# Layer 0's repeated x0: VectorE reads it from SBUF, and ScalarE's copies of it into PSUM are left out

## The chip, the core and the metric

The kernel runs on one core of a Trainium2 chip. The metric is the device time of one execution in microseconds. The kernel before was timed three times; the median is 1043.97 us.

## The reference, cut to what matters

```python
B, M, D = (2048, 32, 16)            # embeddings x0: [2048, 32, 16], float32
xk = x0
for W in (W0, W1, W2):              # W0: [32, 32, 64], W1 and W2: [32, 64, 64]
    xk = relu(einsum('bmd,bhd,mhk->bkd', x0, xk, W))
    outs.append(sum(xk, axis=2))
return concatenate(outs, axis=1)    # [2048, 192]
```

Every layer multiplies x0 with the layer's input, element by element and for every pair (m, h), and contracts the products with W. Layer 0 takes x0 itself as input, so its products are symmetric in m and h, and the kernel needs only 5 of 8 rotations for it.

## The kernel before, in words

The 32768 columns (b, d) are cut into 32 pairs of two blocks of 512 columns. For a pair, SBUF holds `x0rot` (x0 repeated four times over the 128 partitions, in 8 rotations, each 1024 columns) and `x0rep` (x0 repeated four times, not rotated). A product for rotation `a` is `x0rot[:, a]` times the layer's input, repeated in the same manner over 128 partitions, and TensorE contracts it with a 128x64 slice of the weights, accumulating in PSUM. Two matmuls, one for each block, go to the upper and the lower half of the output partitions.

The products are made in chunks of two rotations (128x2048 float32). VectorE makes those called `zv`, in a ring of three buffers, and GpSimd those called `zp`, in a ring of four. The layer's input stands in three places: `xk0` (two buffers in PSUM, first half of the 64 inputs), `xk1` (PSUM, second half, for VectorE) and `half1` (SBUF, second half, for GpSimd, which reads both of its operands from SBUF). ScalarE fills all of them by copies: `fill_xk0`, `fill_half1`, `fill_xk1`. It also takes the relu of the accumulated result out of PSUM into `act_sb` (`relu`, line 488), from which VectorE sums over d (`sum_over_d`, line 374).

The work is written out by hand in periods of two pairs: a first one, 15 like ones (5 trips of 3), and an end. A period has six stages, k0 to k5, and every engine goes through them in this order:

```python
STAGES = [(0, 0), (2, -1), (0, 1), (1, 0), (1, 1), (2, 0)]   # (layer, pair of the period)
VEC_CHUNKS0 = [(0, 0), (0, 2), (0, 4)]                       # layer 0: 3 chunks of VectorE, the last one of half the size
PE_ORDER = [("v", 0), ("g", 0), ("v", 1), ("v", 2), ("g", 1), ("v", 3), ("v", 4), ("g", 2)]
```

k0 and k2 are layer 0: VectorE alone makes their three chunks (c0, c1, c2), and after c0 comes the sum of an earlier stage. The other four stages have five chunks of VectorE and three of GpSimd each. So in the order of the program GpSimd works on k1, k3, k4 and k5 only. It starts a stage when `half1` has been filled for it, and goes on while it has free buffers. `half1` of k1 is filled from the result of the previous period's k4, that of k3 from the result of k0, that of k4 from k2, and that of k5 from k3. `fill_xk0` of k4 follows from k2 as well.

Before, the layer-0 stages take the input from `xk0` too: `fill_x0` (line 544) copies `x0rep` into `xk0`, two copies of 128x512 per stage. `xk0_ready` tells VectorE that `xk0` is filled, and SyncE uses its count for the even buffer to know that `x0rep` may be loaded anew. SyncE issues all loads of the loop.

Of the kernel before, what the change touches and what calls it, by code (L numbers as in the profile page):

```python
# [21 lines left out]
Q = 4  # L22
BLK = 512
PAIRW = 2 * BLK
# [22 lines left out]
VEC_CHUNKS0 = [(0, 0), (0, 2), (0, 4)]  # L47
# [24 lines left out]
def half_of(w, k):  # L72

    return 0 if w.tc == NPERIOD else k % 2
# [57 lines left out]
def build(nc, xt, w0, w0t, w1, w2, out):  # L132
# [7 lines left out]
    with ctx:  # L140
# [221 lines left out]
        @block.vector  # L362
        def _(dve):
            nc.vector.memset(act_sb[:, 1, :], 0.0).then_inc(warm_made, 1)  # L364
            dve.wait_ge(w0_landed, 64)
            nc.vector.tensor_tensor(w0_sb[:], w0_sb[:], w0t_sb[:], ALU.add).then_inc(w0_summed, 1)  # L366

            def sum_over_d(w, k):

                layer, dp = STAGES[k]  # L370
                per, c = set_ord(w, k)
                h = half_of(w, k)
                dve.wait_ge(act_ready[h], w.n(per, c + 1))
                nc.vector.tensor_reduce(sums[:, (2 * w.tc + dp) % RING, layer, :],  # L374
                                        act_sb[:, h, :].rearrange("p (b d) -> p b d", d=D),
                                        axis=AX.X, op=ALU.add).then_inc(act_summed[h], 1)

            def turn(pair, pairs, layers):
                at = slice(pair % RING, pair % RING + pairs)
                nc.vector.transpose(rows[:, at, layers, :], sums[:, at, layers, :]).then_inc(rows_turned, 1)  # L380

            def turn_period(w):

                dve.wait_ge(act_summed[1], w.n(3, set_ord(w, 1)[1] + 1))
                dve.wait_ge(rows_free, w.n(1, 0))
                turn(2 * w.tc - 2, 2, slice(0, 3))

            def stage(w, k):
                layer, dp = STAGES[k]
                pc = 2 * w.tc + dp  # L390
                slot, times = pc % NX, pc // NX + 1
                per, c0 = set_ord(w, k)
                zo = vec_ord(w.tc, k)
                chunks = VEC_CHUNKS if layer else VEC_CHUNKS0
                for c, (s, a) in enumerate(chunks):
                    na = CH if layer else min(CH, A0 - a)
                    if c == 0:
                        dve.wait_ge(xk0_ready[half_of(w, k)], w.n(per, c0 + 1))
                    if s == 1:
                        dve.wait_ge(xk1_ready, w.n(4, big_ord(k) + 1))  # L400
                        if w.tc == 0 and k == 3:
                            dve.wait_ge(half1_ready, 1)
                    if layer < 2:
                        for g, n in loads_of(w, range(a, a + na), times):
                            dve.wait_ge(x_landed[slot][g], n)
                    z = VEC_ALL * w.tc + zo + c
                    if z >= NZV:
                        dve.wait_ge(zv_used, w.n(VEC_ALL, zo + c + 1 - NZV))
                    xk = xk1 if s else xk0[half_of(w, k)]
                    i = nc.vector.tensor_tensor(  # L410
                        zv[:, z % NZV, 0:na], x0rot[:, slot, a:a + na, :],
                        xk[:, :].unsqueeze(1).to_broadcast([128, na, PAIRW]), ALU.mult)
                    i.then_inc(zv_ready, 1)
                    if c == 0:
                        if k >= 2 and not (w.tc == 0 and k == 3):
                            sum_over_d(w, k - 2)
                        elif k < 2 and w.tc > 0 and not (w.tc == NPERIOD):
                            sum_over_d(When(w.tc - 1, w.u), k + 4)

            def first_unit(p, a):  # L420
                z = 3 * p + a // 2
                dve.wait_ge(rep_landed[p], 16 * Q)
                if a < TURNS[p]:
                    dve.wait_ge(turned, sum(TURNS[:p]) + a + 1)  # L424
                    x = turn_buf[TURN_BUF[p][a]][:, :]
                else:
                    dve.wait_ge(x_landed[p][2], 16 * Q)
                    x = x0rot[:, p, a, :]
                if a % 2 == 0 and z >= NZV:
                    dve.wait_ge(zv_used, z + 1 - NZV)  # L430
                i = nc.vector.tensor_tensor(zv[:, z % NZV, a % 2, :], x, x0rep[:, p, :], ALU.mult)  # L431
                i.then_inc(half_made if a % 2 == 0 and a < A0 - 1 else zv_ready, 1)

            def first_period():
                w = When(0)
                for a in range(A0):
                    first_unit(0, a)
                first_unit(1, 0)
                first_unit(1, 1)
                sum_over_d(w, 0)  # L440
                for a in range(2, A0):
                    first_unit(1, a)
                for k in (3, 4, 5):
                    stage(w, k)

            def period(w):
                for k in range(6):
                    stage(w, k)
                turn_period(w)

            first_period()
            with dve.Fori(0, TRIPS) as u:
                for j in range(PER_TRIP):
                    period(When(1 + j, u))
            sum_over_d(When(NPERIOD - 1), 4)
            stage(When(NPERIOD), 1)
            sum_over_d(When(NPERIOD - 1), 5)
            dve.wait_ge(act_summed[1], 3 * NPERIOD - 1)
            dve.wait_ge(rows_free, NPERIOD)
            turn(NPAIR - 2, 2, slice(0, 2))  # L460
            turn(NPAIR - 2, 1, slice(2, 3))
            sum_over_d(When(NPERIOD), 1)
            dve.wait_ge(act_summed[0], 3 * NPERIOD + 1)
            turn(NPAIR - 1, 1, slice(2, 3))
# [3 lines left out]
        def _(act):  # L468
            def relu(w, k):

                layer = STAGES[k][0]
                per, c = set_ord(w, k)
                if layer:
                    act.wait_ge(zp_used, pool_made(w, k))
                else:
                    act.wait_ge(zv_used, vec_made(w, k, len(VEC_CHUNKS0)))
                h = half_of(w, k)
                if w.u is not None or 3 * w.tc + c > 0:
                    act.wait_ge(act_summed[h], w.n(per, c))
                readers = {2: 3, 4: 4, 5: 5, 0: 1}  # L480
                if w.tc == NPERIOD:
                    readers[1] = 1
                if k in readers and (k or w.tc):
                    kr = readers[k]
                    rper, rc = set_ord(w, kr)
                    act.wait_ge(half1_ready, w.n(4, big_ord(kr) + 1))
                    act.wait_ge(xk0_ready[half_of(w, kr)], w.n(rper, rc + 1))
                nc.scalar.activation(act_sb[:, h, :], acc[h][:, :], ACT.Relu).then_inc(act_ready[h], 1)  # L488
# [44 lines left out]
                                          half1[:, o % 2, BLK * blk:BLK * blk + BLK])  # L533
                last.then_inc(xk1_ready, 1)

            def fill_x0(w, k):

                e = STAGES[k][1]
                per, c = set_ord(w, k)
                act.wait_ge(rep_landed[e], w.n(16 * Q, 16 * Q))  # L540
                kb, back = user_before(w, k)
                act.wait_ge(zv_ready, vec_made(w.back(back), kb, half0_chunks(kb)))
                for blk in range(2):
                    last = nc.scalar.copy(xk0[k % 2][:, BLK * blk:BLK * blk + BLK],  # L544
                                          x0rep[:, e, BLK * blk:BLK * blk + BLK])
                last.then_inc(xk0_ready[k % 2], 1)

            def period(w):
                before = When(w.tc - 1, w.u)
                fill_half1(w, 1)  # L550
                fill_x0(w, 0)
                fill_xk0(w, 1)
                relu(before, 5)
                fill_xk1(w, 1)
                relu(w, 0)
                fill_x0(w, 2)
                fill_half1(w, 3)
                fill_xk0(w, 3)
                fill_xk1(w, 3)
                relu(w, 1)  # L560
                rest(w)

            def first_period():

                act.wait_ge(zv_ready, len(VEC_CHUNKS0))
                act.sem_inc(xk0_ready[0], 1)
                relu(When(0), 0)
                act.wait_ge(xk1_ready, 1)
                for blk in range(2):
                    last = nc.scalar.copy(half1[:, 0, BLK * blk:BLK * blk + BLK], xk1[:, BLK * blk:BLK * blk + BLK])  # L570
                last.then_inc(half1_ready, 1)
                act.wait_ge(zv_ready, 2 * len(VEC_CHUNKS0))
                act.sem_inc(xk0_ready[0], 1)
                rest(When(0))

            def rest(w):
# [168 lines left out]
```

## Time and profile before

| | |
|---|---|
| median of 3 runs | 1043.97 us (1043.03 to 1044.12) |
| profiled execution | 1043.84 us, of which the span is 1042.0 us |
| TensorE matmul busy | 1034.3 us, 99% |
| VectorE busy | 949.2 us, 91% |
| GpSimd busy | 877.5 us, 84% |
| ScalarE busy | 764.4 us, 73% |
| granted TensorE clock | 0.999 |

The span is what the profile covers from the first to the last instruction. Busy shares are averages over the span. A wait is shown with the engine that had to wait and the instruction that ended the wait.

### The profile page before, as it was taken

Reading aid. Unit: us, or ns where it says so; the run is one execution under the profiler, and the core shown is the slowest. Engines: PE = TensorE matmul, PEld = TensorE weight load, DVE = VectorE, ACT = ScalarE, POOL = GpSimd, SP = SyncE. Lnnn points to the kernel's source line nnn. Section 1 sums busy time; section 2 is a strip of 40 time slices with the busy share of each in tenths; the row PEclk is TensorE's granted clock in tenths of the full one; section 3 lists DMA queues with packets and bytes.
Section 4 is the critical chain, followed back from the end, with each engine's and each line's share of the span. In section 5 each row is a group of like instructions: output and inputs, shape, how many; then the busy total and the mean of one; then the engine's idle time right before and its main releaser. Section 6 shows DMA issues by size and latency. Waiting matters only on the chain.

```text
span 1042.0 us, 16507 instructions
## 1 busy us (share of the span) xinstructions
PE 1034.3 (99%) x4804; PEld 346.2 (33%) x4804; DVE 949.2 (91%) x536; ACT 764.4 (73%) x1293; POOL 877.5 (84%) x211
## 2 busy tenths in 40 slices
PE   8999999999999999999999999999999999999998
PEld 3333333333333333333333333333333333333332
DVE  5899998999989989899898989999899998998986
ACT  1777768778687877878777787776877878787782
POOL 3997978789787896978969788797878979789695
PEclk9999999999999999999999999999999999999999
DMA  9999096591967839478385974928869196792500
GB/s 239 250 256 268 22 236 148 134 237 38 229 141 160 193 94 233 97 180 209 86 185 119 217 171 106 225 70 195 183 142 234 37 230 135 165 212 67 119 1 8
DMA packets 67440, 163.36 MB, mean 157 GB/s; under 512 B 27936, under 2 KB 28192, under 8 KB 67360
## 3 DMA queue, kind: packets, MB, share of 16 engines
q1 hardware_dynamic: 66304, 160.49, 66.2%
q10 hardware_dynamic: 1056, 1.84, 0.7%
q8 instruction: 46, 0.75, 0.3%
q14 instruction: 34, 0.28, 0.1%
HBM read 160.69 MB, written 9.96 MB: 164 GB/s over the span
## 4 chain that ended last, share of the span: by engine, by line
PE 98%; DVE 1%; DMA 1%; ACTq 0%; issue 0%; ACT 0%; DVEq 0%
PE acc L634 97%; PE acc L658 1%; DMA w0t_sb<-w0t 1%; PE xk L650 0%; DVE zv L431 0%; DVE zv L410 0%; PE xk L667 0%; ACTq L211 0%; DVE sums L374 0%; ACTq L591 0%; ACT act_sb L488 0%; ACTq L590 0%; ACTq L589 0%; DVE rows L380 0%; DVEq L424 0%
## 5 line engine op out<-in xcount | busy, mean ns | idle before, releaser
L345 POOL TENSOR_TENSOR zp<-x0rot,half 128x2048 f32<-128x2048 f32 x192 | 871.8, 4571 | 150.4 <-ACT half L503 134.4
L410 DVE TENSOR_TENSOR zv<-x0rot,xk 128x2048 f32<-128x2048 f32 (+1 forms) x410 | 883.0, 2202 | 73.9 <-ACT xk L503 56.3
L634 PE MATMUL acc<-zv,w_sb 128*64 128x512 f32 x3160 | 712.1, 593 | 0.6 <-DVE zv L410 0.6
L634 PEld LDWEIGHTS acc<-zv,w_sb 128*64 128x64 f32 x3160 | 226.0, 137 | 454.1 <-issue 397.7
L634 PE MATMUL acc<-zp,w_sb 128*64 128x512 f32 x1536 | 362.4, 592 | 0.0
L503 ACT COPY xk<-act_sb 32x512 f32<-32x512 f32 x504 | 292.7, 581 | 67.3 <-DVE zv L410 61.3
L503 ACT COPY half<-act_sb 32x512 f32<-32x512 f32 x504 | 310.6, 616 | 7.8 <-ACT act_sb L488 0.9
L488 ACT ACTIVATE act_sb<-acc 128x512 f32<-128x512 f32 x96 | 57.3, 597 | 179.2 <-PE acc L634 171.5
L634 PEld LDWEIGHTS acc<-zp,w_sb 128*64 128x64 f32 x1536 | 111.4, 137 | 218.2 <-issue 216.5
L532 ACT COPY xk<-half 128x512 f32<-128x512 f32 x126 | 69.8, 587 | 1.5
L374 DVE TENSOR_REDUCE sums<-act_sb 128x32 f32<-128x512 f32 x96 | 65.0, 678 | 5.5 <-ACT act_sb L488 5.5
L544 ACT COPY xk<-x0rep 128x512 f32<-128x512 f32 x60 | 33.2, 588 | 0.4
L431 DVE TENSOR_TENSOR zv<-xk,x0rep 128x1024 f32<-128x1024 f32 x9 | 10.7, 1220 | 2.9 <-PE xk L650 2.2
L488 ACT ACT_TABLE_LOAD x1 | 1.3, 1283 | 15.0 <-DVE zv L431 15.0
L658 PE MATMUL acc<-zv,w_sb 128*64 128x512 f32 x40 | 9.7, 604 | 1.0 <-DVE zv L431 1.0
L650 PE MATMUL xk<-x0rep,pick 32*128 32x512 f32 x36 | 9.8, 616 | 0.0
L366 DVE TENSOR_TENSOR w_sb<-w_sb,w0t_sb 128x320 f32<-128x320 f32 x1 | 0.5, 493 | 7.1 <-DMA w0t_sb<-w0t 7.1
L676 PE MATMUL acc<-act_sb 128*64 128x256 f32 x24 | 5.1, 608 | 1.5 <-DVE act_sb L364 1.5
L380 DVE STREAM_TRANSPOSE rows<-sums 128x192 f32<-128x192 f32 (+2 forms) x18 | 6.2, 348 | 0.1
L650 PEld LDWEIGHTS xk<-x0rep,pick 32*128 32x128 f32 x36 | 3.3, 183 | 5.2 <-issue 5.1
L658 PEld LDWEIGHTS acc<-zv,w_sb 128*64 128x64 f32 x40 | 2.5, 136 | 7.7 <-issue 6.9
L322 POOL TENSOR_SCALAR_AFFINE_SELECT pick<-pick 64x256 f32<-64x256 f32 (+1 forms) x6 | 3.1, 514 | 1.0 <-POOL pick L319 0.2
(15 smaller groups left out, 11.4 us busy)
## 6 DMA issues: line engine op xcount, KB each, us to landing
x0rot<-x_twice SPq DMA_DIRECT2D x380, 256.0 KB, 7.9
x0rot<-x_twice SPq DMA_DIRECT2D x254, 128.0 KB, 8.4
x0rep<-xt SPq DMA_DIRECT2D x126, 128.0 KB, 2.8
x_twice<-xt SPq DMA_DIRECT2D x64, 128.0 KB, 10.2
out<-rows SPq DMA_DIRECT2D x124, 12.0 KB, 6.5
x0rot<-x_twice ACTq DMA_DIRECT2D x4, 256.0 KB, 9.4
w_sb<-w SPq DMA_DIRECT2D x2, 512.0 KB, 15.9
x0rep<-xt ACTq DMA_DIRECT2D x2, 128.0 KB, 2.7
```

Source lines behind the costliest of these rows:

```text
L345: i = nc.gpsimd.tensor_tensor(zp[:, zi], x0rot[:, slot, CH * c:CH * c + CH, :], half1[:, o % 2, :].unsqueeze(1).to_broadcast([128, CH, PAI ...
L374: nc.vector.tensor_reduce(sums[:, (2 * w.tc + dp) % RING, layer, :], act_sb[:, h, :].rearrange("p (b d) -> p b d", d=D), axis=AX.X, op=ALU ...
L380: nc.vector.transpose(rows[:, at, layers, :], sums[:, at, layers, :]).then_inc(rows_turned, 1)
L410: i = nc.vector.tensor_tensor(zv[:, z % NZV, 0:na], x0rot[:, slot, a:a + na, :], xk[:, :].unsqueeze(1).to_broadcast([128, na, PAIRW]), ALU ...
L431: i = nc.vector.tensor_tensor(zv[:, z % NZV, a % 2, :], x, x0rep[:, p, :], ALU.mult)
L488: nc.scalar.activation(act_sb[:, h, :], acc[h][:, :], ACT.Relu).then_inc(act_ready[h], 1)
L503: last = nc.scalar.copy(dst[32 * q:32 * q + 32, BLK * blk:BLK * blk + BLK], act_sb[row:row + 32, parity, :])
L532: last = nc.scalar.copy(xk1[:, BLK * blk:BLK * blk + BLK], half1[:, o % 2, BLK * blk:BLK * blk + BLK])
L544: last = nc.scalar.copy(xk0[k % 2][:, BLK * blk:BLK * blk + BLK], x0rep[:, e, BLK * blk:BLK * blk + BLK])
L634: last = nc.tensor.matmul(acc[half_of(w, k)][K * blk:K * blk + K, :], lhsT, z[:, i, BLK * blk:BLK * blk + BLK], start=first, stop=end)
L650: last = nc.tensor.matmul(turn_buf[buf][:, BLK * blk:BLK * blk + BLK], pick[M * blk:M * blk + M, a, :, :], x0rep[M * blk:M * blk + M, p, B ...
L658: last = nc.tensor.matmul(acc[0][K * blk:K * blk + K, :], w0_sb[:, a, :], zv[:, (3 * p + a // 2) % NZV, a % 2, BLK * blk:BLK * blk + BLK], ...
```

## The change

VectorE's three products of a layer-0 stage read their second operand from `x0rep` in SBUF instead of `xk0` in PSUM, and their first one waits for the load of `x0rep` (`rep_landed`) instead of the copy. `fill_x0` and its two calls in a period are gone. So that SyncE's count stays the same, ScalarE raises `xk0_ready[0]` in the relu of a layer-0 stage, when TensorE has used all three of its products, instead of with the copy.

```diff
-                    if c == 0:
+                    if c == 0 and layer:
                         dve.wait_ge(xk0_ready[half_of(w, k)], w.n(per, c0 + 1))
+                    elif c == 0:
+                        dve.wait_ge(rep_landed[dp], w.n(16 * Q, 16 * Q))
...
-                    xk = xk1 if s else xk0[half_of(w, k)]
+                    xk = x0rep[:, dp, :] if layer == 0 else xk1[:, :] if s else xk0[half_of(w, k)][:, :]
                     i = nc.vector.tensor_tensor(
                         zv[:, z % NZV, 0:na], x0rot[:, slot, a:a + na, :],
-                        xk[:, :].unsqueeze(1).to_broadcast([128, na, PAIRW]), ALU.mult)
+                        xk.unsqueeze(1).to_broadcast([128, na, PAIRW]), ALU.mult)
...
                     act.wait_ge(zv_used, vec_made(w, k, len(VEC_CHUNKS0)))
+                    act.sem_inc(xk0_ready[0], 1)
...
-            def fill_x0(w, k):
-
-                e = STAGES[k][1]
-                per, c = set_ord(w, k)
-                act.wait_ge(rep_landed[e], w.n(16 * Q, 16 * Q))
-                kb, back = user_before(w, k)
-                act.wait_ge(zv_ready, vec_made(w.back(back), kb, half0_chunks(kb)))
-                for blk in range(2):
-                    last = nc.scalar.copy(xk0[k % 2][:, BLK * blk:BLK * blk + BLK],
-                                          x0rep[:, e, BLK * blk:BLK * blk + BLK])
-                last.then_inc(xk0_ready[k % 2], 1)
...
                 fill_half1(w, 1)
-                fill_x0(w, 0)
                 fill_xk0(w, 1)
...
                 relu(w, 0)
-                fill_x0(w, 2)
                 fill_half1(w, 3)
```

In the first period the two signals of `xk0_ready[0]` that ScalarE gave by hand are left out in the same manner, since the relu of layer 0 gives them now.

The instructions of VectorE at the start of a period, stage k0 and the first one of k1, before:

```order
L405 ISA [waits xk0_ready0]
L408 ISA [waits x_landed2_0]
L410 TENSOR_TENSOR zv<-x0rot,xk_0 128x2048 [waits zv_used]
L373 REGISTER_ALU
L374 TENSOR_REDUCE sums<-act_sb 128x32 [waits act_ready0]
L408 REGISTER_ALU [waits x_landed2_1]
L410 TENSOR_TENSOR zv<-x0rot,xk_0 128x2048 [waits zv_used]
L408 REGISTER_ALU [waits x_landed2_2]
L410 TENSOR_TENSOR zv<-x0rot,xk_0 128x1024 [waits zv_used]
L408 REGISTER_ALU [waits xk0_ready1]
L410 TENSOR_TENSOR zv<-x0rot,xk_1 128x2048 [waits zv_used]
```

And of the change, at the same place:

```order
L407 ISA [waits rep_landed0]
L410 ISA [waits x_landed2_0]
L412 TENSOR_TENSOR zv<-x0rot,x0rep 128x2048 [waits zv_used]
L373 ISA
L374 TENSOR_REDUCE sums<-act_sb 128x32 [waits act_ready0]
L410 REGISTER_ALU [waits x_landed2_1]
L412 TENSOR_TENSOR zv<-x0rot,x0rep 128x2048 [waits zv_used]
L410 REGISTER_ALU [waits x_landed2_2]
L412 TENSOR_TENSOR zv<-x0rot,x0rep 128x1024 [waits zv_used]
L410 REGISTER_ALU [waits xk0_ready1]
L412 TENSOR_TENSOR zv<-x0rot,xk_1 128x2048 [waits zv_used]
```

Nothing moved; three instructions have another second operand, and the first waits for a load in place of a copy.

The instructions of ScalarE from the relu of k0 on, to the fill of `xk0` for k3, before (`half` is `half1`):

```order
L488 ACTIVATE act_sb<-acc 128x512 [waits half1_ready,xk0_ready1,act_summed0,zv_used]
L544 COPY xk_0<-x0rep 128x512 [waits zv_ready,rep_landed1]
L544 COPY xk_0<-x0rep 128x512
L495 REGISTER_ALU
L503 COPY half<-act_sb 32x512 [waits xk1_ready,zp_ready,act_ready0]
L503 COPY half<-act_sb 32x512 x7
L521 REGISTER_ALU [waits act_ready0]
L503 COPY xk_1<-act_sb 32x512 [waits zv_ready]
```

And of the change:

```order
L491 ACTIVATE act_sb<-acc 128x512 [waits zv_used,xk0_ready1,half1_ready,act_summed0]
L498 REGISTER_ALU
L506 COPY half<-act_sb 32x512 [waits xk1_ready,zp_ready,act_ready0]
L506 COPY half<-act_sb 32x512 x7
L524 REGISTER_ALU [waits act_ready0]
L506 COPY xk_1<-act_sb 32x512 [waits zv_ready]
```

The two copies that stood between the relu and the fill of `half1` are gone, and the fill follows the relu at once.

## Rows read from the trace of the kernel before

**Rows 1.** The page: the span, busy time by engine, and the chain's shares by engine.

```profile
span 1042.0 us, 16507 instructions
...
PE 1034.3 (99%) x4804; PEld 346.2 (33%) x4804; DVE 949.2 (91%) x536; ACT 764.4 (73%) x1293; POOL 877.5 (84%) x211
...
PE 98%; DVE 1%; DMA 1%; ACTq 0%; issue 0%; ACT 0%; DVEq 0%
```

**Rows 2.** Busy time, 100 to 900 us: PE, PEld, DVE, ACT, POOL; clock; DMA.

```profile
100.00:900.00 800.00, 800.00 (x3726) 265.10 (x3724) 742.91 (x415) 609.53 (x1033) 690.66 (x153) 1.00 0.68 156
```

**Rows 3.** Timeline of VectorE, one period: start, length, instruction, idle time before.

```profile
510.41 2.25 DVE L410 TENSOR_TENSOR zv<-x0rot,xk 128x2048 f32<-128x2048 f32 x1
512.58 0.67 DVE L374 TENSOR_REDUCE sums<-act_sb 128x32 f32<-128x512 f32 x1
513.17 3.40 DVE L410 TENSOR_TENSOR zv<-x0rot,xk 128x2048 f32<-128x2048 f32 x2
517.19 2.29 DVE L410 TENSOR_TENSOR zv<-x0rot,xk 128x2048 f32<-128x2048 f32 x1 [0.62 <-PE acc L634]
...
519.99 11.07 DVE L410 TENSOR_TENSOR zv<-x0rot,xk 128x2048 f32<-128x2048 f32 x5
...
531.57 3.41 DVE L410 TENSOR_TENSOR zv<-x0rot,xk 128x2048 f32<-128x2048 f32 x2
535.25 2.29 DVE L410 TENSOR_TENSOR zv<-x0rot,xk 128x2048 f32<-128x2048 f32 x1 [0.27 <-PE acc L634]
...
548.33 2.29 DVE L410 TENSOR_TENSOR zv<-x0rot,xk 128x2048 f32<-128x2048 f32 x1 [1.41 <-ACT xk L503]
...
573.99 2.25 DVE L410 TENSOR_TENSOR zv<-x0rot,xk 128x2048 f32<-128x2048 f32 x1
```

**Rows 4.** Timeline of TensorE's matmuls, the runs that hold k0 and k2.

```profile
515.25 6.21 PE L634 MATMUL acc<-zv,w_sb 128*64 128x512 f32 x28
...
533.32 6.21 PE L634 MATMUL acc<-zv,w_sb 128*64 128x512 f32 x28
```

**Rows 5.** Timeline of TensorE's weight loads, the first one of k1.

```profile
519.53 0.20 PEld L634 LDWEIGHTS acc<-zv,w_sb 128*64 128x64 f32 x4 [0.70 <-DVE zv L410]
```

**Rows 6.** Timeline of GpSimd in the same period: k1, k3, k4, k5.

```profile
507.62 13.64 POOL L345 TENSOR_TENSOR zp<-x0rot,half 128x2048 f32<-128x2048 f32 x3 [0.19 <-ACT half L503]
526.55 13.62 POOL L345 TENSOR_TENSOR zp<-x0rot,half 128x2048 f32<-128x2048 f32 x3 [5.28 <-ACT half L503]
543.62 13.62 POOL L345 TENSOR_TENSOR zp<-x0rot,half 128x2048 f32<-128x2048 f32 x3 [3.45 <-ACT half L503]
557.39 9.07 POOL L345 TENSOR_TENSOR zp<-x0rot,half 128x2048 f32<-128x2048 f32 x2 [0.16 <-ACT half L503]
```

**Rows 7.** Timeline of ScalarE, from the relu of k0 to the fills for k4.

```profile
519.76 0.60 ACT L488 ACTIVATE act_sb<-acc 128x512 f32<-128x512 f32 x1 [2.56 <-PE acc L634]
520.25 1.10 ACT L544 COPY xk<-x0rep 128x512 f32<-128x512 f32 x2
521.38 5.01 ACT L503 COPY half<-act_sb 32x512 f32<-32x512 f32 x8
...
537.82 0.60 ACT L488 ACTIVATE act_sb<-acc 128x512 f32<-128x512 f32 x1 [2.45 <-PE acc L634]
...
543.48 4.73 ACT L503 COPY xk<-act_sb 32x512 f32<-32x512 f32 x8
```

**Rows 8.** Each line's instructions: count, shortest, median and longest ns, first and last start.

```profile
L345 POOL TENSOR_TENSOR zp<-x0rot,half x192: 4532/4571/4608, 22.1 to 1025.4; 128x2048 f32<-128x2048 f32 x192
...
L410 DVE TENSOR_TENSOR zv<-x0rot,xk x410: 1206/2280/2290, 26.4 to 1029.9; 128x2048 f32<-128x2048 f32 x127, 128x1024 f32<-128x1024 f32 x10
...
L544 ACT COPY xk<-x0rep x60: 582/589/593, 62.4 to 966.0; 128x512 f32<-128x512 f32 x60
```

**Rows 9.** Timeline of the first period: VectorE's products of 128x1024, and GpSimd's first.

```profile
8.92 4.84 DVE L431 TENSOR_TENSOR zv<-xk,x0rep 128x1024 f32<-128x1024 f32 x4
13.68 1.22 DVE L431 TENSOR_TENSOR zv<-x0rot,x0rep 128x1024 f32<-128x1024 f32 x1
22.08 54.16 POOL L345 TENSOR_TENSOR zp<-x0rot,half 128x2048 f32<-128x2048 f32 x12 [14.28 <-ACT half L570]
```

More of the change, by code:

```diff
@@ L563, in first_period @@
             def first_period():
-                act.wait_ge(zv_ready, len(VEC_CHUNKS0))
-                act.sem_inc(xk0_ready[0], 1)
                 relu(When(0), 0)
@@ L571, in first_period @@
                 last.then_inc(half1_ready, 1)
-                act.wait_ge(zv_ready, 2 * len(VEC_CHUNKS0))
-                act.sem_inc(xk0_ready[0], 1)
                 rest(When(0))
```

## The prediction

> **What bounds the kernel now.** I read the page first, for the engine at the limit. TensorE is busy for 1034.3 of 1042.0 us and 98% of the chain of waits lies on it [rows 1]; between 100 and 900 us it is busy in every microsecond, at the full clock [rows 2]. VectorE has 743 busy us of those 800 and GpSimd 691, so both have a little room and neither sets the end.
>
> Then I read one period, engine by engine. VectorE's first product of k0 starts at 510.41 and that of the next period at 573.99 [rows 3], so a period is 63.58 us. There are 15 like ones. TensorE's run that holds k0 is 28 matmul records, 20 of k0 and 8 of the first chunk of k1 [rows 4]; 28 records in 6.21 us, with the last one's pipeline in it, are close to 0.214 us each. From 515.25, 20 of these take 4.28 us, to 519.53, and there the weight load of k1 waited 0.70 us for VectorE [rows 5]. The reader is to see in this that TensorE had just about nothing in stock at that point: VectorE made the first product of k1 from 517.19 to 519.48. It could not be earlier, since it waited 0.62 us for TensorE to free a buffer [rows 3]. The same wait stands ahead of k3, at 535.25. So whatever delays VectorE in k0 or k2 reaches TensorE nearly in full, although TensorE is "99% busy" and VectorE has 9% left.
>
> Last, what GpSimd does at that time: it runs k1 without a pause from 507.62 to 521.26, and k3 from 526.55 to 540.17 [rows 6]. VectorE's layer-0 products, 510.41 to 516.57 and 528.8 to 534.98 (the first of k2 is the last of the row of five [rows 3]), lie wholly inside these two runs.
>
> **What is removed.** Four copies of ScalarE in a period, 60 in all, of 589 ns [rows 8]: 2.36 us a period. ScalarE waits for others much longer than that. The two between the relu of k0 (519.76) and the fill of `half1` [rows 7] delay GpSimd's k3 by 1.1 us, but GpSimd's products come well before they are used. VectorE doesn't wait for these copies. TensorE's own records come to 296 x 0.2144 = 63.46 us in a period of 63.58, so all that could be won is 0.12 x 15 = 1.8 us, under 0.2%, which is about what a measurement of this kernel can tell from no change. Gain: 0. The wait for the load in place of the copy costs 0, since each copy already waited for that load. The later signal to SyncE costs 0: it comes about with the relu of the stage, and SyncE then still waits for products of k1 or k5 of VectorE, which come later.
>
> **What is added.** Six products of a period, four of 128x2048 and two of 128x1024, have both operands in SBUF. The only such product of this shape before is the one at 13.68: 1.22 us, and the four with one operand in PSUM took 4.84, or 1.21 each [rows 9]. By itself the operand's place costs nothing. I leave it at 0.
>
> The Trainium skill (VectorE: DVE Perf Modes, the errata on SBUF sources) has a smaller fixed cost for a source in SBUF than in PSUM, by 62 cycles; worked out from its 0.96 GHz, an estimate, that would be some 65 ns a product. The rows show no such difference, and by either the sum stays the same, as TensorE sets the end.
>
> What the trace does not show is such a product beside a running product of GpSimd: at 13.68 GpSimd had not begun (its first starts at 22.08 [rows 9]), and all other products of VectorE beside GpSimd read one operand from PSUM. Those bear no mark of each other: 2280 ns median and 2290 longest for VectorE, 4532 to 4608 for GpSimd [rows 8]. Lower bound of the cost: 0. Upper bound: the two can't run at the same time at all, and each waits for the end of the other's instruction. Which one? GpSimd needs 4571 ns for 2048 elements with two operands from SBUF, 1.12 ns for each operand element; VectorE needs 2280/2048 = 1.11 ns for an element of each operand. So GpSimd looks like one that fetches its two operands in turn through one path that is full all the time. If VectorE's second operand comes over that path, there is no room for both, and I take the upper bound.
>
> The Trainium skill (SBUF — State Buffer, Who interferes with whom) speaks against this change: an instruction of VectorE with two inputs in SBUF contends with one of GpSimd that reads SBUF, and the one that comes second is blocked until the first is done. No row before shows such a pair. By this rule the sum is the one that follows; by the row at 13.68 alone it would be 0.
>
> **The sum**, by replaying the period. A product of VectorE takes 2.2 us from start to start (11.07 for five), a small one 1.2, the sum 0.6 (512.58 to 513.17) [rows 3]; a product of GpSimd 4.54 (13.62 for three) [rows 6]. Whoever waits goes next.
> - k0: GpSimd's first piece ends at 512.2, so c0, due at 510.4, waits 1.8 and ends at 514.4. GpSimd's second takes 514.4 to 519.0. After the sum, c1 is due at 515.0 and waits 4.0, until 521.2 it runs. GpSimd's third takes 521.2 to 525.8; c2 waits 4.6 and ends at 527.0. The first product of k1 starts there and not at 517.19: 9.8 us late, and TensorE with it, by the stock of nothing above. GpSimd's k1 ends 4.5 us late, before it is needed.
> - k2: TensorE ends k0 0.86 us after c2; relu at 528.2, and the fill (5.0, now with no copies ahead) ends at 533.9, where GpSimd begins k3. VectorE's c0 of k2 is due 11.67 us after the first of k1 (517.19 to 528.86), so at 538.7, just when GpSimd's first piece ends (538.6). If c0 wins: 538.7 to 541, GpSimd to 545.5, c1 to 547.7, GpSimd to 552.3, c2 to 553.5. If it loses: GpSimd to 543.2, c0 to 545.4, GpSimd's third to 549.9, c1 to 552.1 and c2 at once to 553.3. Either way k3 starts at some 553.4 and not at 535.25: 18.1 us late.
> - k3 to k5: no layer 0, no such pair. The relu of k2 and the fills behind it [rows 7] come about 17 late, VectorE's wait of 1.41 at 548.33 [rows 3] vanishes, but TensorE has no gap to make the loss good in. The next period starts 18.1 later.
>
> A period becomes 63.58 + 18.1 = 81.7 us, and 15 of them add 271 us. The first period and the end have no such pair. The span is 1042.0 + 271 = 1313; what lies around it is 1043.84 - 1042.0 = 1.8, and the profiled time stands 0.1 from the median of the runs. **1315 us, 26% slower.** VectorE becomes the engine that TensorE waits for.
>
> **The rivals.**
> 1. As above, or GpSimd keeps its turn for a whole run of three: then c0 waits until 521.3, c1 and c2 run free, k1 starts at 527.4 or 10.2 late, and k2 likewise 8.8: 19 a period, 1329 us. Together 45 in 100. On top of either, TensorE's clock could fall during gaps of 4 us and more, which the trace before doesn't have; if in each of the 30 stages one chunk of 8 records ran at 1.2 GHz, that would be 1.71 x 30 = 51 us more, 1366.
> 2. VectorE keeps its turn between c1 and c2, which stand back to back. k0 then ends at 522.4, 5.2 late for k1; k2's c0 hardly waits, c1 waits 4, and k3 is 9.3 late. 15 x 9.3 = 140: 1184 us. 15 in 100.
> 3. The path is shared more softly. If each of the two products goes at half speed while both run, VectorE's 5.65 us of k0 become 11.3, 5 late for TensorE, twice a period: 150 us, 1194. If VectorE goes first at once and GpSimd alone is held, GpSimd has 54.5 + 11.3 = 65.8 us in a period of 63.58 and becomes the bound: 2.2 x 15 = 33 us, 1077. 20 in 100. For it: nothing in the rows says that whole instructions exclude each other. Against the second form: with GpSimd at work when VectorE comes, it would have to be cut off.
> 4. The other side: there is no contention, as between all pairs that the trace shows [rows 8], and the copies were hidden anyway. No change, 1043 to 1045. It decides if VectorE's second operand doesn't share GpSimd's path; a product beside GpSimd would then take 2.28 us as alone. 13 in 100 within 0.2%, and 3 more for a small gain from ScalarE being freer, 1041.
> 5. A small loss, 0.2 to 3%, by a wait that I don't see: 4 in 100.
>
> **The numbers.** Cases 1 to 3 have 80 in 100, and lie between 1077 and 1366; the range is 1075 to 1370. It is wide because the case with the most weight and the softer ones lie far apart. The likeliest one's own range is 1290 to 1370. Slower by over 0.2%: 84. Within: 13. Faster: 3.
>
> **What would show it.** In the profile after, the products of layer 0 (the line that reads `x0rep`) start late or last longer, by some 9 us a stage in sum, only where GpSimd runs; GpSimd's products around them have gaps or last longer than 4.6 us; k3 to k5 look as before; TensorE has gaps of 4 to 5 us in k0 and k2, put down to VectorE, and its clock may read under 1.00 there. A period is 81 to 83 us. The prediction is wrong if these products keep 2.28 us beside GpSimd (case 4), if only GpSimd's get longer (case 3), or if c1 and c2 stay back to back (case 2).

## The result, and the profile after

The changed kernel takes 1320.19 us (median of 4 runs, 1319.61 to 1323.57) against 1043.76 us of the kernel before beside it: a ratio of 1.2656, with a 95% interval of 1.2633 to 1.2679. The profiled execution took 1319.64 us, with a span of 1317.8.

First the page of the changed kernel: busy time by engine, then groups of instructions (name, operands, count, busy us and mean ns, idle time before them and what ended it).

```profile
PE 1138.0 (86%) x4804; PEld 356.1 (27%) x4804; DVE 1210.2 (92%) x536; ACT 732.8 (56%) x1233; POOL 977.5 (74%) x211
...
L345 POOL TENSOR_TENSOR zp<-x0rot,half 128x2048 f32<-128x2048 f32 x192 | 971.7, 5091 | 326.2 <-ACT half L506 284.8
L618 PE MATMUL acc<-zv,w_sb 128*64 128x512 f32 x3160 | 803.1, 647 | 172.5 <-DVE zv L412 172.5
L412 DVE TENSOR_TENSOR zv<-x0rot,xk 128x2048 f32<-128x2048 f32 x320 | 715.6, 2279 | 89.3 <-ACT xk L506 67.5
L412 DVE TENSOR_TENSOR zv<-x0rot,x0rep 128x2048 f32<-128x2048 f32 (+1 forms) x90 | 431.6, 4821 | 0.0
```

TensorE went from 99% [rows 1] to 86%, and its matmuls now wait 172.5 us for VectorE's products. VectorE's share of busy time hardly moved, 91 to 92%. That is a trap: the 320 products with an operand in PSUM still take 2279 ns, but the 90 with both operands in SBUF take 4821 on average, and a wait inside an instruction is shown as busy time. The two forms kept apart:

```profile
L412 DVE TENSOR_TENSOR zv<-x0rot,x0rep 128x2048 f32<-128x2048 f32 x60 | 306.9, 5116 | 0.0
...
L412 DVE TENSOR_TENSOR zv<-x0rot,x0rep 128x1024 f32<-128x1024 f32 x30 | 126.9, 4231 | 0.0
```

Half the elements take nearly the same time: the wait inside is 2.8 us for a whole product and 3.0 for a half one. So the cost does not shrink with what the instruction reads. Alone they would take 60 x 2.28 + 30 x 1.21 = 173 us; they take 433.8.

Now one period, VectorE's timeline, against [rows 3]:

```profile
639.27 3.91 DVE L412 TENSOR_TENSOR zv<-x0rot,x0rep 128x2048 f32<-128x2048 f32 x1
643.10 0.68 DVE L374 TENSOR_REDUCE sums<-act_sb 128x32 f32<-128x512 f32 x1
643.70 11.46 DVE L412 TENSOR_TENSOR zv<-x0rot,x0rep 128x2048 f32<-128x2048 f32 x2
655.08 2.27 DVE L412 TENSOR_TENSOR zv<-x0rot,xk 128x2048 f32<-128x2048 f32 x1
...
667.98 5.50 DVE L412 TENSOR_TENSOR zv<-x0rot,x0rep 128x2048 f32<-128x2048 f32 x1
...
674.00 7.14 DVE L412 TENSOR_TENSOR zv<-x0rot,x0rep 128x2048 f32<-128x2048 f32 x2
681.06 2.27 DVE L412 TENSOR_TENSOR zv<-x0rot,xk 128x2048 f32<-128x2048 f32 x1
...
695.27 2.29 DVE L412 TENSOR_TENSOR zv<-x0rot,xk 128x2048 f32<-128x2048 f32 x1 [2.56 <-ACT xk L506]
```

GpSimd's timeline in the same period, and at a closer look its single pieces (the windows overlap, so a piece is in more than one row), against [rows 6]:

```profile
636.48 17.60 POOL L345 TENSOR_TENSOR zp<-x0rot,half 128x2048 f32<-128x2048 f32 x3 [0.17 <-ACT half L506]
...
640.99 13.08 POOL L345 TENSOR_TENSOR zp<-x0rot,half 128x2048 f32<-128x2048 f32 x2
...
662.29 15.56 POOL L345 TENSOR_TENSOR zp<-x0rot,half 128x2048 f32<-128x2048 f32 x3 [8.22 <-ACT half L506]
```

These rows tell the turns. GpSimd's first piece of k1 ran from 636.48 to 641.0. VectorE's c0 was due at 639.27, waited 1.7 us and ended at 643.18. GpSimd's second piece is shown from 640.99, but its last two pieces took 13.08 us where two took 9.1 before: the room for the turns of c0 and c1. c1 took 6.01 us and c2, half as large, 5.52. In k2, c0 came 1.2 us after GpSimd's second piece had begun, so it waited through the rest of it (5.50); after c1 GpSimd's run was over, and c2 took its plain 1.2.

TensorE's matmuls in k0 and k1 of that period, against [rows 4]:

```profile
644.12 1.88 PE L618 MATMUL acc<-zv,w_sb 128*64 128x512 f32 x8
649.76 3.59 PE L618 MATMUL acc<-zv,w_sb 128*64 128x512 f32 x8 [3.77 <-DVE zv L412]
655.21 1.08 PE L618 MATMUL acc<-zv,w_sb 128*64 128x512 f32 x4 [1.86 <-DVE zv L412]
657.41 3.68 PE L618 MATMUL acc<-zv,w_sb 128*64 128x512 f32 x8 [1.12 <-DVE zv L412]
660.88 3.12 PE L618 MATMUL acc<-zp,w_sb 128*64 128x512 f32 x8
```

Eight records took 1.88 us before the gap and 3.6 after it: TensorE ran at the lower of its two clock levels, 1.2 GHz. The granted clock in stretches of this period (after the clock stand the DMA share and GB/s):

```profile
644.00:649.70 5.70, 2.00 (x10) 0.42 (x6) 5.70 (x2) 1.71 (x3) 5.70 (x2) 1.00 1.05 224
649.70:655.00 5.30, 3.59 (x8) 0.77 (x8) 5.30 (x2) 0.00 (x0) 4.38 (x1) 0.68 1.04 233
655.00:661.00 6.00, 4.67 (x14) 1.33 (x16) 6.00 (x5) 4.40 (x8) 0.00 (x0) 0.63 1.03 229
```

The mean over the execution is 0.921 where it was 0.999. Whether that costs anything is a question of its own, and two experiments below ask it.

### The profile page after: what moved, and what is told of

Its sections match the earlier page's. It is cut to its first block, busy times and chain, and to the rows that moved or that the text cites. A ratio compares the mean times of both kernels' runs of the same rounds, so it can differ in the third digit from the quotient of the medians.

```text
span 1317.8 us, 16416 instructions
## 1 busy us (share of the span) xinstructions
PE 1138.0 (86%) x4804; PEld 356.1 (27%) x4804; DVE 1210.2 (92%) x536; ACT 732.8 (56%) x1233; POOL 977.5 (74%) x211
## 4 chain that ended last, share of the span: by engine, by line
PE 31%; DVE 30%; issue 24%; ACT 14%; DVEq 1%; DMA 0%; ACTq 0%
PE acc L618 30%; DVE zv L412 27%; ACT xk L506 8%; ACT half L506 5%; DVE sums L374 2%; ACT act_sb L491 1%; PE acc L642 1%; DVE rows L380 0%; PE xk L634 0%; DMA w0t_sb<-w0t 0%; DVEq L410 0%; DVE zv L433 0%; PE xk L651 0%; ACTq L533 0%; ACTq L211 0%
## 5 line engine op out<-in xcount | busy, mean ns | idle before, releaser
L345 POOL TENSOR_TENSOR zp<-x0rot,half 128x2048 f32<-128x2048 f32 x192 | 971.7, 5091 | 326.2 <-ACT half L506 284.8
L618 PE MATMUL acc<-zv,w_sb 128*64 128x512 f32 x3160 | 803.1, 647 | 172.5 <-DVE zv L412 172.5
L412 DVE TENSOR_TENSOR zv<-x0rot,xk 128x2048 f32<-128x2048 f32 x320 | 715.6, 2279 | 89.3 <-ACT xk L506 67.5
L412 DVE TENSOR_TENSOR zv<-x0rot,x0rep 128x2048 f32<-128x2048 f32 (+1 forms) x90 | 431.6, 4821 | 0.0
L618 PEld LDWEIGHTS acc<-zv,w_sb 128*64 128x64 f32 x3160 | 232.6, 146 | 697.9 <-issue 426.1
L618 PE MATMUL acc<-zp,w_sb 128*64 128x512 f32 x1536 | 374.1, 609 | 0.0
L618 PEld LDWEIGHTS acc<-zp,w_sb 128*64 128x64 f32 x1536 | 114.6, 143 | 239.2 <-issue 236.1
L642 PE MATMUL acc<-zv,w_sb 128*64 128x512 f32 x40 | 11.0, 678 | 1.2 <-DVE zv L433 1.2
L642 PEld LDWEIGHTS acc<-zv,w_sb 128*64 128x64 f32 x40 | 2.8, 155 | 9.2 <-issue 8.4
```

Source lines behind the costliest of these rows:

```text
L345: i = nc.gpsimd.tensor_tensor(zp[:, zi], x0rot[:, slot, CH * c:CH * c + CH, :], half1[:, o % 2, :].unsqueeze(1).to_broadcast([128, CH, PAI ...
L412: i = nc.vector.tensor_tensor(zv[:, z % NZV, 0:na], x0rot[:, slot, a:a + na, :], xk.unsqueeze(1).to_broadcast([128, na, PAIRW]), ALU.mult)
L618: last = nc.tensor.matmul(acc[half_of(w, k)][K * blk:K * blk + K, :], lhsT, z[:, i, BLK * blk:BLK * blk + BLK], start=first, stop=end)
L642: last = nc.tensor.matmul(acc[0][K * blk:K * blk + K, :], w0_sb[:, a, :], zv[:, (3 * p + a // 2) % NZV, a % 2, BLK * blk:BLK * blk + BLK], ...
```

## The experiments

The theory: a VectorE product with both operands in SBUF and a GpSimd product, which reads two operands from SBUF, exclude each other, each for a whole instruction, mostly in turns. The rivals: that the copies' removal or the moved signal costs; that the two share bandwidth smoothly; that the loss comes from another engine or from TensorE's clock.

**The two parts apart.** The first kernel keeps the copies and their waits and only moves the operand:

```diff
-                    xk = xk1 if s else xk0[half_of(w, k)]
+                    xk = x0rep[:, dp, :] if layer == 0 else xk1[:, :] if s else xk0[half_of(w, k)][:, :]
```

> One part alone: VectorE's layer-0 products read x0rep from SBUF, but ScalarE still copies it into PSUM and VectorE still waits for the copies. Theory (the place of the operand is the whole cause, by VectorE and GpSimd excluding each other for whole instructions): as the change, 1320 us, give or take 15, since GpSimd's k3 starts 1.1 us later against VectorE's k2 and may win or lose a turn. Rival (a part of the loss comes from the copies' removal or from the signal in the relu): clearly under 1300.

Measured: 1345.22 us, ratio 1.2873 (1.2840 to 1.2906). The whole loss is there, and 25 us more, 10 beyond the spread that I had given. VectorE's k2 in its profile:

```profile
679.06 4.07 DVE L410 TENSOR_TENSOR zv<-x0rot,x0rep 128x2048 f32<-128x2048 f32 x1
...
683.65 11.47 DVE L410 TENSOR_TENSOR zv<-x0rot,x0rep 128x2048 f32<-128x2048 f32 x2
695.04 2.27 DVE L410 TENSOR_TENSOR zv<-x0rot,xk 128x2048 f32<-128x2048 f32 x1
```

With the two copies back ahead of the fill of `half1`, GpSimd's k3 starts 1.1 us later. VectorE's c0 here comes during the first piece and gets the next turn, so that c1 and c2 each wait for another piece: 16.0 us from c0 to the first product of k3, where it was 13.1 in the change's row above. So the removal of the copies saved something here, but only by where it put the turns.

The other kernel is the change with this line instead, in which layer 0 reads whatever stands in the first buffer of `xk0`:

```diff
-                    xk = x0rep[:, dp, :] if layer == 0 else xk1[:, :] if s else xk0[half_of(w, k)][:, :]
+                    xk = xk1[:, :] if s else xk0[half_of(w, k)][:, :]
```

> The other part alone: the copies are out and the signals are those of the change, but VectorE's layer-0 products read PSUM, whatever stands in the first buffer of xk0 (so layer 0's values are not the reference's). Theory: no contention and hidden copies, 1042 to 1045 us. Rival (taking the copies out frees something, or the later signal to SyncE costs): off 1043.8 by more than 2 us.

Measured: 1044.33 us, ratio 1.0003 (0.9986 to 1.0019), 12 runs. The 60 copies left out and the later signal are worth nothing that can be measured. Their most was 1.8 us by the prediction's account of TensorE's records.

**Does GpSimd have to read?** In k1 and k3 of the like periods, GpSimd's products are replaced:

```diff
+                    if k in (1, 3) and w.tc:
+                        end = PAIRW - 1
+                        nc.gpsimd.tensor_tensor(zp[:, zi, 1, end:], x0rot[:, slot, CH * c, end:], half1[:, o % 2, end:], ALU.mult)
+                        i = nc.gpsimd.memset(zp[:, zi].rearrange("p c n -> p (c n)")[:, 0:CH * PAIRW - 1], 0.5)
+                    else:
```

> The change, with GpSimd's six products of k1 and k3 in each like period replaced by a product of 128x1 (it carries the wait) and a memset of the other 2047 columns, so that GpSimd writes SBUF but hardly reads it while VectorE makes layer 0 (the results of k1 and k3 are not the reference's). A memset is also shorter than the product. Theory (the conflict is VectorE's second SBUF operand against GpSimd's reads): VectorE's layer-0 products take 2.3 and 1.2 us again and the time is 1043 to 1047. Rival (any GpSimd instruction, also one that only writes, excludes them, or the conflict is with another engine or the DMAs): products of 3 us and more, and clearly over 1060.

Measured: 1043.65 us, ratio 0.9996 (0.9987 to 1.0006). VectorE's products in this kernel, shortest, median and longest ns:

```profile
L417 DVE TENSOR_TENSOR zv<-x0rot,x0rep x90: 1215/2279/2286, 68.6 to 983.0; 128x2048 f32<-128x2048 f32 x60, 128x1024 f32<-128x1024 f32 x30
```

None of the 90 is longer than 2286 ns. They still read two operands from SBUF, and ScalarE, TensorE and the DMAs work as before, so none of those is the partner. GpSimd's timeline beside VectorE's k0 (c0 from 514.24 to 516.49, c1 and c2 from 517.00 to 520.42):

```profile
513.34 0.19 POOL L347 TENSOR_TENSOR zp<-x0rot,half 128x1 f32<-128x1 f32 x1
513.46 1.80 POOL L348 MEMSET zp<- 128x2047 f32 x1
515.22 1.32 POOL L347 TENSOR_TENSOR zp<-x0rot,half 128x1 f32<-128x1 f32 x1
516.48 1.80 POOL L348 MEMSET zp<- 128x2047 f32 x1
```

A GpSimd product of one column takes 0.19 us, but the one that came at 515.22, during c0, took 1.32: until c0 ended. The memset from 516.48 to 518.28 ran beside c1 at its plain 1.80, and hindered nobody. So the reader is held and the writer is not.

**The size of an instruction.** GpSimd's products cut in two, in the change and, as a control, in the kernel before:

```diff
-                    i = nc.gpsimd.tensor_tensor(
-                        zp[:, zi], x0rot[:, slot, CH * c:CH * c + CH, :],
-                        half1[:, o % 2, :].unsqueeze(1).to_broadcast([128, CH, PAIRW]), ALU.mult)
+                    for r in range(CH):
+                        i = nc.gpsimd.tensor_tensor(zp[:, zi, r, :], x0rot[:, slot, CH * c + r, :],
+                                                    half1[:, o % 2, :], ALU.mult)
```

> The change, with each GpSimd product of 128x2048 issued as two of 128x1024. Theory (exclusion by whole instructions): VectorE waits for pieces of 2.3 us and not 4.5; replaying the period gives k0 5.2 and k2 another 5.9 us late, 11 a period: 1210 us, and up to 20 more for TensorE's clock. Rival (the two share bandwidth element by element, so that the size of an instruction doesn't matter): 1320 us.

> The control of the halved GpSimd pieces: the kernel before with them. Theory: GpSimd has 14% of idle time in a period, the second instruction costs it some 0.1 us, and nothing changes: 1043 to 1046 us. If halving costs GpSimd much more, over 1.5 us per product of 4.5, it becomes the bound and this shows it.

Measured: 1197.52 us (four runs, 1190.08 to 1208.35), ratio 1.1414 (1.1372 to 1.1456), and for the control 1043.75 us, ratio 1.0000 (0.9982 to 1.0018). The same bytes are read by the same engines, and 123 of 276 us are gone: bandwidth shared by the element can't do that. The waits are those of shorter turns:

```profile
661.84 4.25 DVE L412 TENSOR_TENSOR zv<-x0rot,x0rep 128x2048 f32<-128x2048 f32 x1
...
666.61 7.15 DVE L412 TENSOR_TENSOR zv<-x0rot,x0rep 128x2048 f32<-128x2048 f32 x2
673.68 2.27 DVE L412 TENSOR_TENSOR zv<-x0rot,xk 128x2048 f32<-128x2048 f32 x1
```

k0 now takes 11.84 us to the first product of k1, 5.1 more than the 6.78 before [rows 3] and not 9.0. The hand replay had said 5.2. In k2 it had 5.9, and the profile has 3.6 to 4.6.

Cut in four, by the same pattern (each instruction 128x512):

> The change, with each GpSimd product of 128x2048 issued as four of 128x512. Theory (exclusion by whole instructions, turn by turn): VectorE now waits for pieces of 1.2 us. With the last run's halves the waits of a stage were about 2.0 and 3.75 us in k0; by quarters they are 0.6, 0.6 and 1.2, or 2.4 a stage, 5 a period: 1118 us, 1100 to 1140. Rival (bandwidth shared in part, with a floor that pieces don't lower): it stays at 1180 or above.

Measured: 1270.79 us, ratio 1.2162 (1.2141 to 1.2182). Both expectations missed: quarters are slower than halves. Its profile shows where, k0 first and k2 behind it:

```profile
623.89 16.43 DVE L414 TENSOR_TENSOR zv<-x0rot,x0rep 128x2048 f32<-128x2048 f32 x1
...
640.84 3.41 DVE L414 TENSOR_TENSOR zv<-x0rot,x0rep 128x2048 f32<-128x2048 f32 x2
...
655.76 2.42 DVE L414 TENSOR_TENSOR zv<-x0rot,x0rep 128x2048 f32<-128x2048 f32 x1
...
658.70 4.99 DVE L414 TENSOR_TENSOR zv<-x0rot,x0rep 128x2048 f32<-128x2048 f32 x2
```

In k2 the turns are fair and short, 1.4 us late in all. In k0 the first product lasts 16.43 us in this period and 16.4 to 18.4 in all fifteen: it got no turn until GpSimd's run of 12 quarters was over, at 638.17. The run of k1 had begun some 0.5 us before the product was due, without a pause behind k5. The step "whoever waits goes next" does not always hold. The halves had two such cases, 15.08 us in the first like period and 13.42 at 583.20, against 4.2 to 4.3 us in the thirteen others.

Two twins asked what decides it: quarters in k1 alone, and with or without an instruction that doesn't read between them. The first adds, behind each quarter (of 511 columns then), this line:

```diff
+                                i = nc.gpsimd.memset(zp[:, zi, r, last:last + 1], 0.5)
```

> Open from the run with quarters: there the first layer-0 product of k0 came 0.5 us after GpSimd's k1 had begun, right behind k5, and lasted 16.4 us, until GpSimd's whole run of 12 quarters was over, while c1 and c2 of k2 got every second turn. This kernel: the change, with quarters in k1 alone, each of 511 columns and followed by a memset of the 512th (that column is not the reference's), so that after each quarter comes an instruction that doesn't read. Theory A (GpSimd keeps its turn because its next reading instruction follows without a gap): with the memsets k0 waits 0.6 to 1.3 us a product, about 2.5 in all, k2 loses 8 as in the change, 10.5 a period: 1195 to 1215 us. Theory B (what decides is something else, as the moment of arrival): like the twin without memsets, whatever that gives.

> The twin: the change, with quarters in k1 alone and nothing between them; k3, k4 and k5 keep whole products. GpSimd's k1 then starts where it did, 2.8 us ahead of VectorE's k0. Theory A (a run of short products without gaps never lets VectorE in): c0 of k0 waits for the rest of 12 quarters, 12 us, then c1 and c2 are free; 12 + 8 a period: 1335 to 1345 us. Theory B (it was the moment of arrival, right at the start of the run; from the middle of a run VectorE gets its turn): 2.5 in k0 and 8 in k2: 1195 to 1215 us.

Measured: 1238.45 us (ratio 1.1861, 1.1844 to 1.1878) with the memsets and 1248.29 us (1.1966, 1.1908 to 1.2023) without. Theory A fell: without any pause the turns were fair. k0 and k2 of the twin without memsets:

```profile
218.63 3.10 DVE L419 TENSOR_TENSOR zv<-x0rot,x0rep 128x2048 f32<-128x2048 f32 x1
...
222.25 4.97 DVE L419 TENSOR_TENSOR zv<-x0rot,x0rep 128x2048 f32<-128x2048 f32 x2
...
238.72 3.74 DVE L419 TENSOR_TENSOR zv<-x0rot,x0rep 128x2048 f32<-128x2048 f32 x1
...
242.99 11.47 DVE L419 TENSOR_TENSOR zv<-x0rot,x0rep 128x2048 f32<-128x2048 f32 x2
```

k0 waits 0.85 + 1.57 = 2.4 us, as expected of quarters. The times are still 23 to 53 us above what theory B gave. k2 went the costly way of the kernel with the copies kept: c0 waited 1.5 us, and c1 and c2 8.1 together. That is not the main part, though: k0 and k2 together lose 10.9 us in this period, near the 10.5 of the theory. The period is 77.39 us, 13.8 more than before, and the other 2.9 were lost from k3 to k5, where the theory had nothing.

What makes VectorE miss many turns in a row stays open. The short product is not enough for it, since this twin has it. It is not needed either: in the next kernel, whose GpSimd products are whole, the first product of k0 waited in its first like period through the rest of one piece and two more:

```profile
64.97 13.39 DVE L412 TENSOR_TENSOR zv<-x0rot,x0rep 128x2048 f32<-128x2048 f32 x1
```

The moment of arrival may be what counts, but the 13.42 of the halves came 2.7 us into the run, like its fair neighbours.

**Do the losses of the stages add?** Only k0 reads SBUF; `fill_x0` and its call for k2 stay:

```diff
-                    xk = x0rep[:, dp, :] if layer == 0 else xk1[:, :] if s else xk0[half_of(w, k)][:, :]
+                    xk = x0rep[:, dp, :] if k == 0 else xk1[:, :] if s else xk0[half_of(w, k)][:, :]
```

> Half the change: only k0 reads x0rep from SBUF and has no copies; k2 reads the copy in PSUM as before. Theory: the losses of the stages add, since TensorE has nothing in stock at either: k0's share is 9.0 of 16.9 us a period, 15 x 9.0 = 136, with some more from the clock: 1180 to 1200 us. Rival (one stage's lateness is made good later in the period by VectorE's idle time, only both together are too much): under 1130.

Measured: 1200.82 us, ratio 1.1503 (1.1474 to 1.1532): 157 us for k0 alone, just above the 1180 to 1200 that the theory gave. Nothing is made good later in the period. It is also 21 us more than the waits of k0, 15 x 9.0.

**TensorE's clock.** Matmuls that nobody reads fill TensorE's gaps, in the change (after c0 of k0 and k2, and after c1 of k0):

```diff
+                    if layer == 0 and (c == 0 or (c == 1 and k == 0)):
+                        if c == 0:
+                            pn, cn = set_ord(w, k + 1)
+                            pe.wait_ge(act_ready[1], w.n(pn, cn))
+                        for _ in range(3):
+                            for blk in range(2):
+                                nc.tensor.matmul(acc[1][K * blk:K * blk + K, :], w0_sb[:, 0, :],
+                                                 w_sb[1][:, 0:4, :, :], start=True, stop=True)
```

> The change, with matmuls that nobody reads, three pairs after the first product of k0 and k2 and three after the second of k0, into the accumulator that the next stage clears; they fill most of TensorE's gaps there. Theory: the granted clock, which fell to 0.6 and 0.7 around these gaps, stays at 1, and the 1.2 us that VectorE waited for TensorE in k1 vanish: 1295 to 1310 us. Rival (the clock cost nothing, since VectorE sets the pace there): 1318 to 1325 us, or more where the fillers come in the way.

Measured: 1330.35 us, ratio 1.2745 (1.2723 to 1.2766). The mean clock came back to 0.970, and the time did not: it is 10 us longer where the theory wanted 10 to 25 less. The rival comes nearer, with its "or more", but the fillers also moved the turns, so this run does not give the price of the clock. In the profile VectorE's k2 was due 11.6 us after the first product of k1 and no longer 12.9, but that only brought it to the other side of a turn:

```profile
656.90 2.27 DVE L412 TENSOR_TENSOR zv<-x0rot,xk 128x2048 f32<-128x2048 f32 x1
...
668.48 2.36 DVE L412 TENSOR_TENSOR zv<-x0rot,x0rep 128x2048 f32<-128x2048 f32 x1
...
671.36 11.48 DVE L412 TENSOR_TENSOR zv<-x0rot,x0rep 128x2048 f32<-128x2048 f32 x2
682.76 2.27 DVE L412 TENSOR_TENSOR zv<-x0rot,xk 128x2048 f32<-128x2048 f32 x1
```

From the first product of k1 to that of k3 it is 25.9 us, and in the changed kernel's rows above 26.0. c0 won its turn and c1 and c2 paid for it. The same fillers in the two gaps of the kernel with k0 alone, where k2 has no turns to wait for:

> The kernel in which only k0 reads SBUF, with matmuls that nobody reads in TensorE's two gaps of k0 (three pairs each, into the accumulator that the next stage clears). It measured 1200.8 us without them, 157 more than before, of which the three waits of k0 explain 9.0 a period or 136. Theory (the other 1.4 us a period are TensorE at the lower clock right after the gaps, which here nothing else hides, while in the full change the turn of k2 absorbed them): with the fillers the clock stays up and it takes 1178 to 1188 us. Rival (the clock costs nothing here either): 1198 to 1205.

Measured: 1193.10 us, ratio 1.1409 (1.1372 to 1.1446), 7.7 us less, of the 13 to 23 that the theory wanted; the runs are 1188.15 to 1196.42. The profile, of the run of 1196.42, shows why it is only a part. VectorE's timeline, the end of k5 in three periods and the first product of k3 before each:

```profile
544.93 2.29 DVE L412 TENSOR_TENSOR zv<-x0rot,xk 128x2048 f32<-128x2048 f32 x1 [1.73 <-PE acc L634]
583.38 0.38 DVE L380 STREAM_TRANSPOSE rows<-sums 128x192 f32<-128x192 f32 x1
...
617.57 2.29 DVE L412 TENSOR_TENSOR zv<-x0rot,xk 128x2048 f32<-128x2048 f32 x1 [0.27 <-PE acc L634]
656.02 0.37 DVE L380 STREAM_TRANSPOSE rows<-sums 128x192 f32<-128x192 f32 x1
...
691.79 2.29 DVE L412 TENSOR_TENSOR zv<-x0rot,xk 128x2048 f32<-128x2048 f32 x1 [1.73 <-PE acc L634]
730.24 0.37 DVE L380 STREAM_TRANSPOSE rows<-sums 128x192 f32<-128x192 f32 x1
```

Where the wait ahead of k3 is 0.27 us, as before the change [rows 3], the period is 72.64 us: 63.58 plus 9.06, the waits of k0 and nothing else. Where it is 1.73, the period is 74.22; there TensorE still took 3.50 us for the 8 records after the second filler. So the lower clock costs about 1.6 us in such a period, and the fillers kept it up in nine of the 15. In the first like period they also stood in the way: c0 of k0 took 13.41 us there, TensorE had no gap left to fill behind it, and the period is 79.23 us against 74.07 without them.

## Why the prediction was right

**The mechanism held.** VectorE's second operand in SBUF and GpSimd's reads exclude each other by whole instructions. The trace before could not show it, and my argument from the rows (two operands in turn through one full path) was a guess that pointed the right way; no run tests the path itself. The evidence is the half-size product that takes as long as the whole one, the return to 2.28 us once GpSimd only writes, and the 123 us that come back when GpSimd's instructions are halved. The page of the Trainium skill that I had cited, SBUF — State Buffer, in Who interferes with whom, also says that a GpSimd instruction which only writes does not contend, and the memset of 1.80 us beside VectorE's product agrees. Its rule that the second waits until the first is done fits the changed kernel's rows, but not the products of 13 to 18 us above, which waited through several instructions of GpSimd; there the measurement decides.

**The waits, one by one.** For k0 I had waits of 1.8, 4.0 and 4.6 us; the rows give 1.7, 3.8 and 4.3, and k1 came 9.0 late (15.81 from c0 to k1, less 6.78) and not 9.8. For k2 I had left open who wins the turn at a near tie and found both to end alike. The profile has both: of the 15 like periods c0 lost in nine (5.5 to 6.2 us) and won in six (2.4 us, once 3.1), and from the first product of k1 to that of k3 it is 26.0 us when it loses, in the period shown, and 25.9 when it wins, in the next one. The tie was read a little off: the rows give 11.59 us from k1 to c0 (517.19 to 528.78 [rows 3]), not 11.67. In the changed kernel it was 12.9 where c0 lost, because VectorE waited 1.2 us in k1 for TensorE at its lower clock; c0 then waited that much less for its turn. In the period shown k3 came another 7.9 us late, against my 8.3. The two make 16.9, and I had 18.1.

**The step that missed** is the one for the rest of the period: I wrote that VectorE's wait of 1.41 us ahead of k4 vanishes. In the period shown it grew to 2.56. The relu of k2 came 3.7 us after the first product of k3 (681.06 to 684.76), where it had been 2.6 (535.25 to 537.82 [rows 3, 7]), and the fills behind it are late by that. TensorE's records there, and the clock in two stretches:

```profile
680.06 6.21 PE L618 MATMUL acc<-zv,w_sb 128*64 128x512 f32 x20 [4.04 <-DVE zv L412]
```

```profile
680.06:682.00 1.94, 1.94 (x6) 0.68 (x8) 1.94 (x2) 0.00 (x0) 0.00 (x0) 0.60 1.06 228
682.00:684.00 2.00, 2.00 (x8) 0.54 (x6) 2.00 (x3) 0.00 (x0) 0.00 (x0) 0.54 1.03 234
```

Twenty records took as long as 28 did before [rows 4], 1.7 us more than their share. Twelve of them, those of c1 and c2, stand ahead of the relu. By an estimate from these rows, at the full clock the relu would have come 2.0 us after the first product of k3, and the wait would have shrunk to some 0.8. So the step failed by the clock, which the sum had left out. In the six periods in which c0 wins, the wait did shrink, to 0.7 to 1.2 us, but the one ahead of k5 grew from 2.1 to between 2.8 and 3.1; TensorE has no gap there to make anything good in, as predicted.

In the period shown this gave back about 1 us of what the waits fell short of: it has 17.9 us more than before, 16.9 and that 1. The mean over eight periods, from 638.97 to 1294.73 by the transpositions at their ends, is 81.97 us, against my 81.7; those in which c0 of k2 wins are mostly longer, as the one after it with 82.64. The closeness of 1315 to 1320 is in part the sum of two small errors of opposite sign.

**No stock at TensorE** held: the kernel with k0 alone loses all of its 9.06 us a period and 1.4 more, with VectorE idle 9% of the time. The busy share would have promised room.

**The clock.** I had it as a possible addition of up to 51 us, and nothing in the sum. It did fall, to 0.6 and 0.7 after gaps of 3.8 and 1.9 us and to 0.5 and 0.6 after the one of 4.0, and TensorE was busy for 1138.0 us with the same records that had taken 1034.3. How much of the 276 us that makes is not settled: with the fillers in the change nothing was won, but they moved the turns too. Where no turn hides it, it is 1.6 us in a period, in the kernel with k0 alone.

**The rivals.** No contention (1043 to 1045) is what two kernels measured, with the operand in PSUM and with GpSimd writing only, so it was the right price for the wrong case. VectorE keeping its turn from c1 to c2 (1184) is ruled out by c2's 5.52 us. Soft sharing is ruled out by the halves. GpSimd keeping its turn through a run did not happen in any of the 15 like periods of the changed kernel; it did with quarters, in two periods of the halves, and in the first like period of both kernels with k0 alone.

## What to carry to other kernels

Where VectorE and GpSimd work side by side, count the SBUF operands of each VectorE instruction: one in PSUM costs ScalarE some copies and keeps the two apart, and a second one in SBUF, beside a GpSimd instruction that reads SBUF, makes both take turns of whole instructions. Price such a turn by replaying one period of the timeline, since its cost hangs on who comes first by a microsecond, and look at the mean time of an instruction by its form, because this wait is booked as busy time. Then ask how much stock the bounding engine has at that point; idle time elsewhere in the period gave nothing back here.

## What the runs showed of the hardware

- A blocked instruction looks busy on both sides: a GpSimd product of one column, 0.19 us alone, is shown with 1.32, and VectorE's of 1024 columns, 1.21 alone, with 5.52.
- Turns are not always fair. With GpSimd's products cut to 128x512 a VectorE product waited 14 us or more, through 12 of them, in all 15 like periods, and in a near twin it waited 0.85 in the period shown. With whole products of 128x2048 it happened once in each of two kernels, 13.4 us. What decides it is not settled.
- Smaller pieces of GpSimd cost it little: in the kernel before, halves left the time where it was, 1043.75 us.
